# Prefix rows loaded in order, a second bank for turned rows, and routed visits reordered among shared steps

### What does this kernel compute?

```python
xn = _layernorm(x, axis=-1)                      # x: (4, 2048, 2048)
# attention: 16 q heads, 4 k/v heads, head size 128
q = q * cos + _rotate_half(q) * sin              # k likewise, repeated 4 times
qf, kf = elu(q) + 1.0, elu(k) + 1.0
state = state + k_s[..., :, None] * v_s[..., None, :]; z = z + k_s     # scan over tokens
out = (qf . state) / (qf . z + 1e-6) @ Wo.T
# experts: 8, top 2, I = 1408; shared expert SI = 5632
logits = x @ router_w.T;  top_w, top_i = top_k(softmax(logits), 2)
h = silu(x @ w_gate[e]) * (x @ w_up[e]);  expert_out = h @ w_down[e]
shared = (silu(x @ sw_gate) * (x @ sw_up)) @ sw_down
x = x + attention(xn) + routed + sigmoid(xn @ shared_gate_w) * shared
```

### Which lines change?

Five things change. (1) The prefix rows were loaded by ScalarE's queue, one chunk a turn, and all main rows by SyncE's at the start; now SyncE loads both by turns, each pair behind the arrival of an earlier one, and ScalarE's order in a turn is copies of main rows, one statistic, copies of prefix rows, the other statistic. The store of zeros still waits for all main rows. (2) The scatter is issued after four pairs of query projections, and no more after two, and the rotations stand in another order within a pair. (3) The second half of a turned row block goes to the down projection's next bank, not to the one bank that both halves shared. (4) The visits run in the order 512, 512, 512, 512, 64, 416, 128, 344, 192, 296, 256, and the first five are early. (5) The merge of late visits with shared steps lowers its supply rate until at most 13 shared steps are left for the end; of the 60 there were 24 left at the end, and there are 13 now. The reload of three main chunks waits for the first `cp` step's place in SyncE's list.

```diff
--- before.py
+++ after.py
@@ -49,21 +49,25 @@
             return sizes
 
 
-VSIZE = visit_sizes()
-NV = len(VSIZE)
+
+RSIZE = visit_sizes()
+NV = len(RSIZE)
+RROW = [128 * sum((n + 127) // 128 for n in RSIZE[:j]) for j in range(NV + 1)]
+NSLOT = RROW[NV]
+ORDER = [0, 1, 2, 3, 10, 4, 9, 5, 8, 6, 7]
+VSIZE = [RSIZE[r] for r in ORDER]
 VSUB = [(n + 127) // 128 for n in VSIZE]
-VROW = [128 * sum(VSUB[:j]) for j in range(NV + 1)]
-NSLOT = VROW[NV]
+VROW = [RROW[r] for r in ORDER]
 NU = SI // IFF
 PIECE = 2048
 
 THIRD = [(0, 4), (4, 8), (8, 11)]
 NRING = 11
 
-RATE = 0.310
+RATE = 0.330
 TAIL = 13
 
-EARLY = 4
+EARLY = 5
 
 
 def make_schedule():
@@ -94,16 +98,18 @@
     for oc in range(N_PK // 2, N_ITEM // 2):
         first = 2 * oc
         q = oc - N_PK // 2
-        cell = [("pj", first, 0)]
         more = min(first - 1 - rotated, 3) if q >= 2 else 0
-        cell += [("rt", rotated + k, 0) for k in range(min(more, 2))]
-        cell.append(("pj", first + 1, 0))
-        cell += [("rt", rotated + k, 0) for k in range(2, more)]
-        rotated += max(more, 0)
-        if rotated >= N_PK and q >= 6 and q - 6 < TCH:
-            c = q - 6
-            cell = [("kt", c, 0)] + cell[:1] + [("sm", c, 0)] + cell[1:] + [("sm", c, 1)]
-        if q == 1:
+        rt = [("rt", rotated + k, 0) for k in range(max(more, 0))]
+        rotated += len(rt)
+        c = q - 6
+        turn = rotated - len(rt) >= N_PK and 0 <= c < TCH
+
+        lead = rt[:1] if len(rt) == 3 else []
+        rest = rt[len(lead):]
+        cell = lead + ([("kt", c, 0)] if turn else []) + [("pj", first, 0)] + rest[:1]
+        cell += ([("sm", c, 0)] if turn else []) + [("pj", first + 1, 0)] + rest[1:]
+        cell += [("sm", c, 1)] if turn else []
+        if q == 3:
             cell.append(("sx", 0, 0))
         cells.append(cell)
     cells.append([("vp", 1, ct) for ct in range(TCH)] + [("rt", n, 0) for n in range(rotated, N_ITEM)] + [("cp", 0, 0)])
@@ -146,25 +152,34 @@
         return (14.6, 2.1) if kind == "sg" else (20.1, 2.88)
 
 
-    held = 11.0
-    ri = si = 0
-    after_down = False
-    while ri < len(routed):
-        us, mb = cost(routed[ri])
-        late = held < mb
-        if si < len(shared) - TAIL and (late or (after_down and routed[ri][0] != "rx")):
-            us, mb = cost(shared[si])
-            order.append(shared[si])
-            si += 1
-            after_down = False
-        else:
-            kind, j, ft = routed[ri]
-            after_down = (after_down and kind == "rx") or (kind == "rd" and (VSUB[j] < 4 or ft % 2 == 1))
-            order.append(routed[ri])
-            ri += 1
-        held = min(NRING * 1.05, max(held - mb, 0.0) + RATE * us)
-
-    for n, step in enumerate(shared[si:]):
+
+    def merge(rate):
+        steps, held = [], 11.0
+        ri = si = 0
+        after_down = False
+        while ri < len(routed):
+            us, mb = cost(routed[ri])
+            late = held < mb
+            if si < len(shared) - TAIL and (late or (after_down and routed[ri][0] != "rx")):
+                us, mb = cost(shared[si])
+                steps.append(shared[si])
+                si += 1
+                after_down = False
+            else:
+                kind, j, ft = routed[ri]
+                after_down = (after_down and kind == "rx") or (kind == "rd" and (VSUB[j] < 4 or ft % 2 == 1))
+                steps.append(routed[ri])
+                ri += 1
+            held = min(NRING * 1.05, max(held - mb, 0.0) + rate * us)
+        return steps, shared[si:]
+
+    rate = RATE
+    while len(merge(rate)[1]) > TAIL:
+        rate -= 0.002
+    steps, rest = merge(rate)
+    order += steps
+
+    for n, step in enumerate(rest):
         order.append(step)
         if n >= 4 and n % 2 == 0 and n - 4 < TCH:
             order += [("cg", n - 4, 0), ("cg", n - 3, 0)]
@@ -296,6 +311,7 @@
     PS = [nc.alloc_psum_tensor("ps%d" % i, [128, 512], F32) for i in range(7)]
     PT = nc.alloc_psum_tensor("pt", [128, 1024], BF16)
     PT2 = PS[6].bitcast(BF16)
+    PSB = [p.bitcast(BF16) for p in PS]
 
 
     def oa(ct, lo=0, hi=DM):
@@ -383,6 +399,11 @@
         return bass.AP(t, col, [[t.shape[1], 128], [s1, n1], [s2, n2]])
 
     RBANK = [0, 1, 4]
+
+    def turn_bank(n):
+
+        return RBANK[(sum(VSUB[s[1]] for s in SCHED[:n] if s[0] == "rd") + 1) % 3]
+
     PAIRS = [[2, 3], [5, 6]]
     WO_BANK = [2, 3, 5, 6]
     WO_CT = [5, 6, 7, 0, 1, 2, 3, 4]
@@ -600,23 +621,38 @@
                                        start=(cc == 0), stop=(cc == 15))
                     ins.then_inc(s_grp, 1)
 
-            def routed_x(xs, sub, n):
+
+            turned = {}
+
+            def turned_copied(bank):
+                if bank in turned:
+                    t.wait_ge(s_xe, turned.pop(bank))
+
+            def routed_x(xs, j, n):
                 t.wait_ge(s_xrow[xs % 2], 16 * (xs // 2 + 1))
                 if before(n, "kt"):
                     t.wait_ge(s_ktev, before(n, "kt"))
+                if xs:
+                    t.wait_ge(s_xe, 2 * xs - 1)
+                bank = turn_bank(n)
                 for hh in range(2):
-                    if xs or hh:
-                        t.wait_ge(s_xe, 2 * xs + hh)
+                    if hh:
+                        turned_copied(bank)
+                        dq = sum(VSUB[s[1]] for s in SCHED[:n] if s[0] == "rd")
+                        if dq >= 2:
+                            t.wait_ge(s_yev, dq - 1)
                     for k in range(8):
                         ic = hh * 8 + k
-                        ins = t.transpose(PT[:, k * 128:(k + 1) * 128], xrow(xs)[:, ic * 128:(ic + 1) * 128],
-                                          IDB[:, :])
+                        ins = t.transpose((PSB[bank] if hh else PT)[:, k * 128:(k + 1) * 128],
+                                          xrow(xs)[:, ic * 128:(ic + 1) * 128], IDB[:, :])
                     ins.then_inc(s_grp, 1)
+                turned[bank] = 2 * xs + 2
 
             def routed_gate_up(j, i, n, p):
                 k, nt = j * IFCH + i, VSIZE[j]
                 if i == 0:
                     t.wait_ge(s_xe, 2 * sum(VSUB[:j + 1]))
+                    turned.clear()
                     if j:
                         t.wait_ge(s_yev, 4 * sum(VSUB[:j]))
                 loaded(p)
@@ -644,6 +680,7 @@
                     dq = 4 * sum(VSUB[:j]) + ft * VSUB[j] + sub
                     if dq >= 3:
                         t.wait_ge(s_yev, dq - 2)
+                    turned_copied(RBANK[dq % 3])
                     for i in range(IFCH):
                         ins = t.matmul(PS[RBANK[dq % 3]][:, :], hr(j, i * VM + sub * 128, i * VM + sub * 128 + 128),
                                        piece(p + i // 4)[:, (i % 4) * 512:(i % 4 + 1) * 512],
@@ -710,7 +747,7 @@
                 elif kind == "wo":
                     output(a, p)
                 elif kind == "rx":
-                    routed_x(xs, b, n)
+                    routed_x(xs, a, n)
                     xs += 1
                 elif kind == "rg":
                     routed_gate_up(a, b, n, p)
@@ -943,13 +980,14 @@
                     o = oa(ct, fq * 512, (fq + 1) * 512)
                     v.tensor_tensor(o, o, PS[WO_BANK[(fq * TCH + k) % 4]][:, :], ALU.add).then_inc(s_woev, 1)
 
-            def routed_x(xs, j, sub, g):
+            def routed_x(xs, j, sub, n, g):
+                src = (PT, PSB[turn_bank(n)])
                 cols = min(128, VSIZE[j] - sub * 128)
                 for hh in range(2):
                     v.wait_ge(s_grp, g + hh + 1)
                     dst = OAB if j < EARLY else KV
                     v.tensor_copy(bass.AP(dst, hh * 8 * VM + sub * 128, [[dst.shape[1], 128], [VM, 8], [1, cols]]),
-                                  bass.AP(PT, 0, [[PT.shape[1], 128], [128, 8], [1, cols]])).then_inc(s_xe, 1)
+                                  bass.AP(src[hh], 0, [[src[hh].shape[1], 128], [128, 8], [1, cols]])).then_inc(s_xe, 1)
 
             def routed_h(j, i, g):
                 k, nt = j * IFCH + i, VSIZE[j]
@@ -1003,7 +1041,7 @@
                 elif kind == "wo":
                     wo_add(a, g)
                 elif kind == "rx":
-                    routed_x(xs, a, b, g)
+                    routed_x(xs, a, b, n, g)
                     xs += 1
                 elif kind == "rg":
                     routed_h(a, b, g)
@@ -1015,11 +1053,6 @@
                     combine(a)
 
         def prog_scalar(s):
-            def load_prefix(pc):
-                if pc >= 3:
-                    s.wait_ge(s_xnp, pc - 2)
-                s.dma_start(xslot(pc), d_xp[pc * 128:(pc + 1) * 128, :]).then_inc(s_xp[pc % 3], 16)
-
             def rstd(k):
                 s.wait_ge(s_var, k + 1)
                 s.activation(STAT[:, 4 * k + 2:4 * k + 3], STAT[:, 4 * k + 1:4 * k + 2], AF.Ln, bias=EPS2[:, 0:1])
@@ -1027,20 +1060,8 @@
                 s.activation(STAT[:, 4 * k + 3:4 * k + 4], STAT[:, 4 * k + 2:4 * k + 3], AF.Exp,
```

(40 more changed lines are left out.)

### What did one profiled run look like?

The page is one execution under the profiler, slowest core; times in us unless marked ns, Lnnn a source line. Parts: engine busy times, 40 slices in busy tenths (PEclk is TensorE's granted clock), DMA queues, the critical chain, the costliest instruction groups (busy, mean ns, idle before and its releaser), DMA issues.

```text
span 2649.1 us, 32578 instructions; the slowest of 8 cores (2633.3 to 2649.1 us)
## 1 busy us (share of the span) xinstructions
PE 2351.3 (89%) x12436; PEld 1194.1 (45%) x12436; DVE 564.7 (21%) x1020; ACT 450.2 (17%) x737; POOL 498.3 (19%) x601
## 2 busy tenths in 40 slices
PE   3496689889989899699989999798989979999999
PEld 3462334334444344345454645446444444444444
DVE  5520543222122211111001010120001210253112
ACT  2211334323424333001101111000100000000000
POOL 0012011112222121013231313213222222220000
PEclk8578889999999999799999999999989989999999
DMA  9759646657797888739999999989999899976443
GB/s 286 236 95 208 111 90 109 121 118 127 134 198 133 179 137 172 186 64 151 203 174 183 177 183 177 158 156 170 168 173 169 153 164 170 210 205 135 75 79 117
DMA packets 122054, 414.08 MB, mean 156 GB/s; under 512 B 13616, under 2 KB 14128, under 8 KB 116784
## 3 DMA queue, kind: packets, MB, share of 16 engines
q0 software_dynamic: 85968, 311.04, 70.0%
q1 hardware_dynamic: 25568, 75.79, 8.8%
q10 hardware_dynamic: 10368, 25.17, 2.7%
HBM read 630.67 MB, written 67.11 MB: 263 GB/s over the span
## 4 chain that ended last, share of the span: by engine, by line
PE 73%; DMA 14%; DVE 4%; issue 4%; DVEq 2%; ACT 2%; POOL 1%; SPq 0%; ACTq 0%; POOLq 0%
PE ps L667 21%; PE ps L684 11%; PE ps L648 11%; PE ps L627 9%; PE ps L635 9%; DMA WA<-sw_gate_up 5%; PE ps L496 4%; PE ps L598 3%; DMA OA<-x_main 2%; DMA WA<-x_prefix 2%; PE pt L612 1%; PE ps L517 1%; DMA WA<-w_down_b,U 1%; PE ps L459 1%; DMA WA<-sw_down_b 1%
## 5 line engine op out<-in xcount | busy, mean ns | idle before, releaser
L667 PE MATMUL ps<-XN,WA 128*128 128x512 bf16 x1696 | 374.3, 381 | 5.0 <-DMA WA<-sw_gate_up 5.0
L667 PEld LDWEIGHTS ps<-XN,WA 128*128 128x128 bf16 x1696 | 165.9, 98 | 205.9 <-issue 10.3
L667 PE MATMUL ps<-XN,U 128*128 128x512 bf16 x1120 | 249.4, 382 | 7.4 <-DMA U<-sw_gate_up 5.5
L1190 POOL DMA_INDIRECT WA<-w_gate_up,U x132 | 125.3, 949 | 456.5 <-PE ps L667 90.3
L966 DVE TENSOR_TENSOR A<-GS,ps 128x512 bf16<-128x512 f32 x88 | 60.5, 687 | 614.3 <-PE ps L667 614.3
L684 PE MATMUL ps<-U,A 128*128 128x512 bf16 x768 | 173.8, 385 | 13.7 <-DMA WA<-sw_down_b 6.2
L667 PEld LDWEIGHTS ps<-XN,U 128*128 128x128 bf16 x1120 | 109.8, 98 | 141.6 <-issue 13.4
L1118 ACT ACTIVATE GS<-ps 128x512 f32<-128x512 f32 x88 | 52.6, 597 | 594.1 <-PE ps L667 594.1
L1190 POOL DMA_INDIRECT U<-w_gate_up,U x110 | 104.2, 947 | 257.0 <-PE ps L648 58.6
L1127 ACT COPY YST<-ps 128x512 f32<-128x512 f32 x128 | 75.0, 586 | 443.1 <-PE ps L648 416.4
L684 PE MATMUL ps<-WA,A 128*128 128x512 bf16 x640 | 143.4, 382 | 3.5 <-DVE OA L979 3.5
(11 more groups left out here) (213 smaller groups left out, 2744.7 us busy)
## 6 DMA issues: line engine op xcount, KB each, us to landing
WA<-sw_gate_up POOLq DMA_DIRECT2D x53, 512.0 KB, 23.9
U<-sw_gate_up POOLq DMA_DIRECT2D x35, 512.0 KB, 21.9
OA<-x_main SPq DMA_DIRECT2D x16, 1024.0 KB, 27.8
x_slots<-YST SPq DMA_DIRECT2D x1, 16384.0 KB, 66.9
y_slots<-YST SPq DMA_DIRECT2D x64, 256.0 KB, 9.8
y_slots<-YST ACTq DMA_DIRECT2D x64, 256.0 KB, 9.5
U<-sw_down_a POOLq DMA_DIRECT2D x18, 512.0 KB, 21.5
WA<-x_prefix ACTq DMA_DIRECT2D x8, 1024.0 KB, 11.8
```

The source lines that it names most:

```text
L667: ins = t.matmul(PS[PAIRS[k % 2][half]][:, :], piece(p + half)[:, ic * 128:(ic + 1) * 128], XN[:, ic * NT + tt * 512:ic * NT + tt * 512 + ...
L1190: g.indirect_dma_start(piece(n, width), None, src.ap(), bass.IndirectOffsetOnAxis(ap=U32I[:, col:col + 1], axis=0)).then_inc(s_piece[n % N ...
```

### How long did it take before?

| | |
|---|---|
| median of 3 runs | 2650.01 us (2649.77 to 2892.51) |
| profiled execution | 2650.64 us |
| its span, slowest core | 2649.1 us (cores 2633.3 to 2649.1) |
| TensorE busy | 2351.3 us, 89% |
| VectorE, ScalarE, GpSimd busy | 564.7, 450.2, 498.3 us |
| granted TensorE clock, mean by core | 0.942 to 0.947 |
| DMA out of HBM | 630.67 MB; 263 GB/s read and written over the span |
| GpSimd's DMA queue | 70.0% of the 16 engines' span |

### What happened to the run time?

Change in run time: -5.3%.

| | before | after |
|---|---|---|
| ratio of the times | 1 | 0.9466, 95% interval 0.9438 to 0.9493 |
| time of that ratio | 2650 us | 2509 us |
| profiled execution; its span | 2650.64; 2649.1 us | 2508.71; 2506.8 us |
| TensorE busy (idle in the span) | 2351.3 (298) us | 2321.2 (186) us |
| spans of the cores | 2633.3 to 2649.1 us | 2491.7 to 2506.8 us |

Two of the new kernel's four runs fell into a disturbed state of the chip, which puts their plain median at 2654.76 us; the ratios here, and the rows by stage, leave such runs and cores out.

What follows compares the result with a forecast made beforehand. TensorE is busy for 2351 of 2649 us, so mainly idle time can be won back. The sum was 2650 - 38 - 10 - 57 - 15 + 20 = 2550 us; predicted 2552 us, range 2505 to 2605.

Steps and rivals of the forecast that it cites:

- The first loop: First 165 us: a turn should take 11 to 12 us in place of 14 to 20, 35 to 40 us less.
- The scatter's place: 19.9 us wait for a query weight behind the scatter: two more pairs of projections ahead of it, 10 us less.
- The second bank: Copies of turned rows: saves part of the 66 us that TensorE waits for them, 15 us less.
- The late part: 1250 to 2450 us: 11 more shared steps between routed visits, 30 of 88 us idle stay, 55 to 60 us less.
- The small visit ahead: Early stage: takes on 31 us of matmuls that only change place, and weight waits of its own, 20 us more.
- The fear of the prediction: Early stage can't feed the 64-row visit, clearing store holds up scatter: 2660 us; slower by over 2% had chance 0.02.

### Why the total was right, and which terms were not

The prediction said 2552 us, within 2505 to 2605 us, and faster; 2509 us was measured. The kernel gained 141 us where the terms of the sum made 100 us. The main cause of the gain is idle time of TensorE that went away in three places: the first loop, the turning of rows, and the late part, where shared steps now cover the loads of routed weights. These three, with the scatter's place, took 185 us off (2650 to 2465 us); on core 5 139 us of this is idle time (298 to 159 us) and 48 us is busy time for the same work (2351 to 2303 us), at a mean clock of 0.972 in place of 0.943. The early place of the 64-row visit gave 44 us back. The forecast had 120 us for what these parts win and 20 us for what the visit costs, so it was 65 us short on the one and 24 us on the other. That 2509 us lies inside the range, 4 us above its lower end, is luck in part: without the dear visit the kernel takes 2465 us. Point by point:

**The first loop: right, short by about a quarter.** The prediction said that rows loaded in the order of use, a later clearing store, and ScalarE's copies ahead of the statistics bring a turn from 14 to 20 us down to 11 to 12 us, 38 us in all. A turn came to 9.6 us, which is VectorE's own work in it without a gap, and the stage from 165.3 to 112.8 us. With the first loop alone put back, the kernel took 2555.5 and 2567.2 us, at least 46 us more than 2509 us. Mean TensorE clock in this stage went from 0.67 to 0.74, between the two clock levels (1.2 and 2.4 GHz), and its busy time from 84 to 79 us; that this shortened the stage is not shown. The DMA engines were about as busy (share 0.82 before, 0.87 after) and moved more in the shorter time (231 and 267 GB/s): the rows now came in the order of need, a prefix chunk in 7.7 us in place of 11.8 us, and the 16 MB clearing store, which began at 45.8 us before and at 72.1 us after, no longer ran beside most of them. The Trainium skill, "DMA: Bandwidth & Descriptors", section "Issuing engines are not separate DMA queues", says that the queues of all engines feed the same 16 DMA engines; by that rule moving the prefix loads from ScalarE's to SyncE's queue gives no bandwidth by itself. The share is in line with it, but no run here moved these loads alone. Which of the three edits of the loop gave how much was not tried.

**The scatter's place: about as said.** 10 us were expected from two more pairs of projections ahead of the scatter. The wait for query weights fell from 19.9 to 6.3 us, and the early stage gained 16 us by this, the rotations and the later reloads together: with one bank for turned rows and the early visits as before it took 867.8 us in place of 883.4 us. How much of it is the scatter's is open. The scatter itself now starts at 165.2 us, 1 us after the clearing store has landed (72.1 + 92.1 us), where its slots are ready at about 138 us: before, it waited for the slots (192 us), now for the store. This is the part given back that the prediction had allowed for.

**The second bank: the term failed in size.** The prediction took 15 us of the 66 us that TensorE waited for copies of turned rows. With one bank put back (and the visits in the order of before) the kernel took 2521 and 2523 us against 2465 us: 56 us. Most of this wait goes, from 62.5 to 12.8 us on core 5, since the second half's transposes have a bank of their own and no longer wait for the copy of the first half. TensorE's idle time in the whole span fell by less, from 190 to 159 us (2515.5 - 2325.1 and 2462.1 - 2303.0): other waits took a part of the place. What was left out entirely is the clock: with one bank the waits came 33 times in the span, and without them the same 3765 matmuls of the early stage took 764.4 us and no more 782.9 us, at 0.98 in place of 0.95. The Trainium skill, "TensorE: Matmul & The Clock Gate", section "Part 1: The HAM clock gate", says that the lower clock is the default and activity releases it; by that rule a wait costs more than its length, and the trace agrees, with these 18 us.

**The late part: right in kind, too small.** The prediction kept 30 us of the 88 us of idle time between 1250 and 2450 us and took 57 us. In fact 6 us stayed (1194.45 of 1200 us busy). The merge alone, with the order of before, brought the kernel from 2539 to 2465 us: 74 us. Its late part on core 5 got 61 us shorter, 44 us by less idle time and 17 us by less busy time for the same 8161 matmuls (1478.7 to 1462.0 us, mean clock 0.97 to 0.98); the clock was no term of the sum here either. In the new order, with the supply rate of the merge alone put back, the late part took 80 us more, and the profiled execution 2583 us, 74 us more. A shared gate and up step holds TensorE for 13.8 us with two pieces of weights, and one of a visit of 256 rows for 3.5 us (in the trace of before its groups start 1.74 or 1.75 us apart, two to a step) with two pieces as well; of the shared steps 24 had stood behind the last visit, which ended at 2261 us; the DMA engines were 60% busy from there to the end, and 41% from 2450 us on. 11 of these steps now stand where loads are short.

**The small visit ahead: the step that failed.** The prediction said that the early stage had room for it, because the DMA share from 500 to 1250 us was 0.77, and set 20 us of waits against it, its 31 us of matmuls only changing place. With the order put back alone the kernel took 2465 us, and with the 64-row visit early and the others in falling order 2508 us: the early visit costs 44 us net. By the early visit the early stage grows by 106 us on core 5 and the late part shrinks by 77 us; on core 1 it is 120 and 54 us, in the median of the eight cores 111 and 68 us. Of the 106 us 63 us are idle time of TensorE (56.2 to 119.0 us), against the 20 us of the prediction, and 43 us are busy time; the visit's matmuls take 32 us in the late part.

Two things were wrong with the share of 0.77. It was an average over 750 us, 147 us of which lie in the output projection, where the share is 0.58; the list puts the visit's steps at the end of the early ones, behind four visits, and there the share was higher in the kernel before:

```profile
916.90:1048.70 131.80, 128.41 (x605) 58.40 (x604) 22.63 (x35) 46.46 (x63) 28.73 (x34) 0.99 0.83 148
```

And it was read in a kernel whose early stage was slower. The loads of the early stage stay the same when the other parts of the change shorten it from 883 to 821 us, so its mean share rises from 0.74 to 0.85. In the last 132 us of the early stage without the 64-row visit the DMA engines are already 92% busy, with TensorE at full clock:

```profile
800.00:931.80 131.80, 128.94 (x616) 58.97 (x615) 22.54 (x35) 47.02 (x64) 28.74 (x34) 1.00 0.92 162
```

With it, TensorE goes from piece to piece at the rate of the loads. The timeline of core 5 shows it:

```profile
955.54 1.01 PE L671 MATMUL ps<-OA,WA 128*128 128x64 bf16 x16 [2.72 <-DMA WA<-w_gate_up,U]
959.20 1.01 PE L663 MATMUL ps<-OA,WA 128*128 128x64 bf16 x16 [2.21 <-DMA WA<-w_gate_up,U]
961.89 1.01 PE L671 MATMUL ps<-OA,WA 128*128 128x64 bf16 x16 [1.68 <-DMA WA<-w_gate_up,U]
965.33 1.01 PE L663 MATMUL ps<-OA,U 128*128 128x64 bf16 x16 [2.43 <-DMA U<-w_gate_up,U]
```

A piece comes about every 3.3 us ((965.33 - 955.54) / 3), and 16 matmuls of 64 columns use it up in 1.01 us. The attention steps between the groups are too short to fill that time. At that rate the visit's 34 pieces take 111 us, an estimate that takes the down pieces at the price of the others; a share of 0.92 leaves some 11 us free of 132 us. After the waits the granted clock is low: the same 16 matmuls took 0.63 us in the late part before, and 0.63 us at the visit's first steps, ahead of the waits for weights. The visit's down steps and then the output projection wait too, since their weights queue behind it; waits of TensorE on core 5 of the new kernel:

```profile
PE ps L685 <- DMA WA<-w_down_b,U: 15.2, 3, 6.3
PE ps L619 <- DMA U<-wo_fq: 12.2, 1, 12.2
PE ps L671 <- DMA WA<-w_gate_up,U: 11.9, 5, 3.2
```

In the late part, among shared steps of 13.8 us, more of the visit's loads is hidden, though not all: with the order put back and the merge filling, there are 68 us of idle time in it for all seven visits, 45 us more than without the small one, where the early stage pays 63 us. Whether another place in the early stage would have room for it was not tried. The fear of the prediction, that an early stage which can't feed the small visit makes the whole slower than before, had the right mechanism, and the clearing store did hold up the scatter, by some 26 us, but the other parts outweighed both.

**Turns of large and small visits: nothing.** With the 64-row visit early and the others in falling order the time was 2508 us, and the late part 1452.0 us against 1453.4 us. Once the merge has filled the gaps, 22 and 24 us of idle time are left in either order of the late part.

The sum by times: 2650 to 2539 us by the start, the bank, the scatter, the rotations and the reloads; to 2465 us by the merge; back to 2509 us by the early 64-row visit. The four 512-row visits early, all others late, with the rest of the change kept, is the faster kernel by 44 us.

### What carries over to other kernels?

Room for more loads is read from the stretch where they will land, not from a mean, and after the other parts of a change are counted: a DMA share of 0.77 over 750 us was 0.83 where the loads landed, and 0.92 there once the stage had got shorter. Put the steps with much work per byte where the weights are late, and keep few of them for a stretch in which the DMA engines are idle. Taking away a small wait that recurs before every block can win more than the idle time that goes, since the clock comes back with it: with the second bank 31 us of idle time went in the whole span, and 53 us of the span of core 5.

### What did the runs show of the hardware?

Over the 139 us with recurring waits of 0.6 to 6.3 us for weights (0.6 to 3.2 us before the groups of 64 columns) and one of 12.2 us the mean granted clock was 0.72; 16 matmuls of 64 columns took 1.01 us there and 0.63 us behind long matmuls. In that stretch the DMA share stood at 1.03 and GpSimd's pieces came at one per 3.3 us. The 16 MB clearing store took 66.9 us to land from 45.8 us on, beside the later prefix rows, and 92.1 us from 72.1 us on, where the first weight loads were issued beside it at 89.5 us.
